# A perceiver layer with routed experts: softmax division spread by DMA, router operations merged, narrow expert blocks that hold the activations still

### Which function is being tuned?

```python
x = x + xattn(layernorm(x), ctx_768, ctx_768, ...)   # softmax(q k^T / sqrt(32)) v, then @ Wo + bo
x = x + attn(layernorm(x), ...)                      # value width 0: adds zeros
# mixture of experts on xn = layernorm(x):
logits = xn @ router_w + router_b                    # 8 experts
keep   = top_k(logits, 2)
gating = softmax(where(keep, logits, -1e30))
h = relu(xn @ w1[e] + b1[e])                         # hidden size 2048
y = h @ w2[e] + b2[e]
x = x + sum_e gating[:, e] * y_e
```

### What was edited?

Four parts. (1) After each of the first seven batches the reciprocals go to a scratch tensor in memory and come back by four broadcast loads, and GpSimd multiplies them in; the last batch keeps the matmuls. (2) Router operations that ran once per tile of tokens run once on all four. (3) In a narrow block the second layer holds the activations as the stationary operand and streams w2's 512 columns in three passes; the outputs lie in rows at once, so nothing is turned. VectorE's sums and ScalarE's gating run as before in both bodies (the sums' result is unused in a narrow block). (4) The narrow body stands first in the branch, and the turned outputs use banks 0 and 1 in place of 4 and 5.

```diff
+            def spread(b):                                   # on SyncE's queue, at s == 1 of the next batch
+                sp.wait_ge(pv_free, frees(b, STEPS))
+                sp.dma_start(rinv_dram, rinv_t[:]).then_inc(rinv_stored, 16)
+                sp.wait_ge(rinv_stored, 16 * (b + 1))
+                by_head = rinv_dram.rearrange("(h g i) q -> h i g q", h=2, i=2)
+                for i in range(2):
+                    for h in range(2):
+                        to = HALF * i + HD * h
+                        sp.dma_start(rinv_by_dim[to:to + HD], by_head[h:h + 1, i].broadcast_to([HD, GROUPS, NQ])
+                                     ).then_inc(rinv_loaded, 16)
...
+            def normalise(b):                                # on GpSimd, at s == 2 of the next batch
...
+                pool.wait_ge(pv_taken, b + 2)
+                pool.wait_ge(rinv_loaded, 64 * (b + 1))
+                nc.gpsimd.tensor_tensor(ot_raw[:, :, tokens], ot_raw[:, :, tokens], rinv_by_dim[:],
+                                        ALU.mult).then_inc(scaled, 1)
...
-            def spread(b):                                   # on TensorE, at s == 0 of the next batch
-                pe.wait_ge(pv_free, frees(b, STEPS))
-                for g in range(GROUPS):
-                    last = pe.matmul(ps[:, PV_BANK, 2 * P + g * NQ:2 * P + (g + 1) * NQ], pick[:, g, :], rinv_t[:],
-                                     start=True, stop=True)
-                last.then_inc(spread_ready, 1)
...
-            for t in range(TT):
-                last = nc.vector.tensor_scalar(is_first[:, t, :], expert_no[:], top_atf[:, t, 0:1], None, ALU.is_equal)
-            step(last)
-            for t in range(TT):
-                last = nc.vector.scalar_tensor_tensor(out=keep[:, t, :], in0=expert_no[:], scalar=top_atf[:, t, 1:2],
-                                                      in1=is_first[:, t, :], op0=ALU.is_equal, op1=ALU.add)
+            step(nc.vector.tensor_tensor(is_top[:], experts, both_tops, ALU.is_equal))
+            nc.vector.tensor_tensor(keep[:], is_top[:, :, 0, :], is_top[:, :, 1, :], ALU.add).then_inc(keep_ready, 1)
...
+            def outputs_by_rows(b, c):
+
+                g, i = c // 4, c % 4
+                pe.wait_ge(w2_split, pieces_done(b, g, i // PIECE))
+                pe.wait_ge(h_split, HT * b + c + 1)
+                if c == 0:
+                    pe.wait_ge(y_summed, KD * b + KD)
+                    pe.wait_ge(y_taken[0], y_taken_by(b))
+                last = three_pass(pe, ps[:, 0, :], h_mix[:, c % 4, 0, 0:P], h_mix[:, c % 4, 1, 0:P], w_hi[g % 2][:, 1, i, :],
+                                  w_lo[g % 2][:, 1, i, :], c == 0, c == HT - 1)
+                if c == HT - 1:
+                    last.then_inc(y_product, KD)
...
                 hidden(b + 1, 0)
-                turn_outputs(b)
+                if n == BLOCK:
+                    turn_outputs(b)
+                else:
+                    pe.wait_ge(y_product, KD * (b + 1))
+                    pe.sem_inc(y_turned, BT)
                 hidden(b + 1, 1)

             with pe.Fori(0, blocks) as b:
-                is_wide = pe.value_load(wide[0:1, bass.ds(b, 1)], min_val=0, max_val=1)
-                with pe.If(is_wide > 0):
+                is_narrow = pe.value_load(narrow[0:1, bass.ds(b, 1)], min_val=0, max_val=1)
+                with pe.If(is_narrow > 0):
+                    block(b, P)
+                with pe.Else():
                     block(b, BLOCK)
-                with pe.Else():
-                    block(b, P)
```

More of the change, by code:

```diff
@@ L94, in bass_perceiver_layer_kernel @@
     q_dram = nc.dram_tensor("q_scratch", (D, T), F32, kind="Internal").ap()
+    rinv_dram = nc.dram_tensor("rinv_scratch", (2 * STEPS, NQ), F32, kind="Internal").ap()
     xn_dram = nc.dram_tensor("xn_scratch", (T, D), F32, kind="Internal").ap()
@@ L133, in bass_perceiver_layer_kernel @@
         rinv_t = sb("rinv_t", [2 * STEPS, NQ], F32)
+        rinv_by_dim = sb("rinv_by_dim", [P, GROUPS, NQ], F32)
         fold = sb("fold", [P, NQ], F32)
@@ L261, in bass_perceiver_layer_kernel @@
         negtop = sb("negtop", [P, TT], F32, moe)
-        is_first = sb("is_first", [P, TT, E], F32, moe)
+        is_top = sb("is_top", [P, TT, 2, E], F32, moe)
         keep = sb("keep", [P, TT, E], F32, moe)
@@ L282, in bass_perceiver_layer_kernel @@
         base = sb("base", [P, TABLE], F32, moe)
-        owned = sb("owned", [P, TABLE, E], F32, moe)
-        owned_n = sb("owned_n", [P, TABLE, E], F32, moe)
         left = sb("left", [P, TABLE], F32, moe)
         left2 = sb("left2", [P, TABLE], F32, moe)
-        wide = sb("wide", [P, TABLE], I32, moe)
+        narrow = sb("narrow", [P, TABLE], I32, moe)
         table_f = sb("table_f", [P, TABLE + 1], F32, moe)
@@ L318, in bass_perceiver_layer_kernel @@
         pv_free, spread_ready = sem("pv_free"), sem("spread_ready")
+        rinv_stored, rinv_loaded, scaled = sem("rinv_stored"), sem("rinv_loaded"), sem("scaled")
         pt_ready, pt_high, pt_split = sem("pt_ready"), sem("pt_high"), sem("pt_split")
@@ L332, in bass_perceiver_layer_kernel @@
         lanes_cleared, b2_high, b2_split, b2_product = sem("lanes_cleared"), sem("b2_high"), sem("b2_split"), sem("b2_product")
-        wide_ready = sem("wide_ready")
+        narrow_ready = sem("narrow_ready")
         counts_product, table_ready, keep_ready = sem("counts_product"), sem("table_ready"), sem("keep_ready")
@@ L364, in frees @@
         def frees(b, s):
-            return 1 + (STEPS + 1) * b + s
+            return 1 + STEPS * b + s
         def value_units_done(b, s):
@@ L468, in _, with batch @@
             sp.wait_ge(q_stored, 16)
-            def batch(b, last):
+            def spread(b):
[8 more added lines that the diff above has]
+                                     ).then_inc(rinv_loaded, 16)
+            def batch(b, last, first=False):
                 for s in range(STEPS):
@@ L474, in batch @@
                         load_queries(b + 1)
+                    if s == 1 and not first:
+                        spread(b - 1)
                     if not (last and s + 2 >= CHUNKS):
@@ L481, in batch @@
                         load_ctx(nb, (s + 2) % CHUNKS, s % 2)
-            with sp.Fori(0, B - 1) as b:
+            batch(0, False, True)
+            with sp.Fori(1, B - 1) as b:
                 batch(b, False)
@@ L598, in _, with batch @@
             split_ctx(CHUNKS + 1, 0, 16 * (CHUNKS // 2 + 1), UNIT0[CHUNKS - 1])
-            def batch(b, last):
+            def normalise(b):
+                tokens = slice(b * NQ, (b + 1) * NQ) if isinstance(b, int) else bass.ds(b * NQ, NQ)
+                pool.wait_ge(pv_taken, b + 2)
+                pool.wait_ge(rinv_loaded, 64 * (b + 1))
+                nc.gpsimd.tensor_tensor(ot_raw[:, :, tokens], ot_raw[:, :, tokens], rinv_by_dim[:],
+                                        ALU.mult).then_inc(scaled, 1)
+            def batch(b, last, first=False):
                 for s in range(STEPS):
+                    if s == 2 and not first:
+                        normalise(b - 1)
                     if not (last and s + 1 >= CHUNKS):
@@ L611, in batch @@
                         place_queries(b + 1, s // 2)
-            with pool.Fori(0, B - 1) as b:
+            batch(0, False, True)
+            with pool.Fori(1, B - 1) as b:
                 batch(b, False)
@@ L794, in step @@
                 if last and s == CHUNKS - 1:
-                    act.wait_ge(pv_free, frees(B - 1, 0))
+                    act.wait_ge(scaled, B - 1)
                     context_high(slice(0, TILES_BEFORE * P))
@@ L821, in _ @@
             deviations(0)
-            act.wait_ge(pv_free, frees(B, 0))
+            act.wait_ge(pv_free, frees(B, 1))
             context_high(slice(TILES_BEFORE * P, T))
@@ L902, in gate_rows @@
                     act.wait_ge(y_turned, BT * b + u + 1)
-                    nc.scalar.activation(y_gated[0:ROWS[u], u, :], ps[0:ROWS[u], 4 + u, :], ACT.Identity,
+                    nc.scalar.activation(y_gated[0:ROWS[u], u, :], ps[0:ROWS[u], u, :], ACT.Identity,
                                          scale=gate_cur[0:ROWS[u], u:u + 1]).then_inc(y_taken[u], 1)
@@ L1065, in tokens_of, with normalise_last @@
                 return slice(b * NQ, (b + 1) * NQ) if isinstance(b, int) else bass.ds(b * NQ, NQ)
-            def normalise(b, bank=PV_BANK):
+            def normalise_last():
+                b = B - 1
                 dve.wait_ge(pv_taken, b + 2)
-                dve.wait_ge(spread_ready, b + 1)
+                dve.wait_ge(spread_ready, 1)
                 nc.vector.tensor_tensor(ot_raw[:, :, tokens_of(b)], ot_raw[:, :, tokens_of(b)],
-                                        ps[:, bank, 2 * P:4 * P].rearrange("p (g q) -> p g q", g=GROUPS),
+                                        ps[:, FOLD_BANK, 2 * P:4 * P].rearrange("p (g q) -> p g q", g=GROUPS),
                                         ALU.mult).then_inc(pv_free, 1)
```

(66 more changed lines are left out.)

### Where does the old version spend its time?

One profiled execution on the slowest core, in us unless ns is written; L12 is line 12 of the kernel. 1 busy time (PEld: TensorE's weight loads), 2 busy tenths in 40 slices (PEclk: granted clock), 3 DMA queues, 4 the chain that ended last, 5 costly groups with the idle time before them and its releaser, 6 DMA issues.

```text
span 1150.4 us, 25118 instructions
## 1 busy us (share of the span) xinstructions
PE 1107.4 (96%) x8079; PEld 1068.9 (93%) x8080; DVE 1005.9 (87%) x2292; ACT 730.2 (63%) x1506; POOL 499.4 (43%) x440
## 2 busy tenths in 40 slices
PE   6999999999999999999999999998799999999996
PEld 5899999999999999999999999986799999999995
DVE  7689989989989989898998999988689888988986
ACT  3556565656656565756565666654478777777774
POOL 5555656555647555665666473350011121211211
PEclk9999999999999999999999999999799999999998
DMA  5322121212122121212112211133788877778873
GB/s 189 103 75 66 43 75 41 65 54 62 49 69 61 45 74 41 65 50 65 44 48 67 65 51 35 41 120 146 221 250 262 276 239 232 248 264 275 246 249 109
DMA packets 82111, 137.52 MB, mean 120 GB/s; under 512 B 11560, under 2 KB 36264, under 8 KB 82080
## 3 DMA queue, kind: packets, MB, share of 16 engines
q1 hardware_dynamic: 78544, 129.12, 34.8%
q0 software_dynamic: 3536, 8.00, 3.5%
HBM read 129.96 MB, written 7.14 MB: 119 GB/s over the span
## 4 chain that ended last, share of the span: by engine, by line
PE 83%; DVE 8%; ACT 4%; issue 4%; DVEq 0%; DMA 0%; POOL 0%; SPq 0%; ACTq 0%; POOLq 0%
PE ps L1634 14%; PE ps L426 13%; PE ps L428 12%; PE ps L427 12%; PE ps L1468 8%; PE ps L1526 7%; PE ps L1635 5%; PE ps L1507 4%; PE ps L1508 4%; ACT w_hi L838 1%; DVE mx L1109 1%; PE ps L1480 1%; DVE k_mix L1010 1%; DVE yt L1322 1%; DVE w_lo L1191 1%
## 5 line engine op out<-in xcount | busy, mean ns | idle before, releaser
L565 POOL TENSOR_TENSOR ctx_hi<-ctx_raw,no_query 128x1152 fp32r<-128x1152 f32 x64 | 141.8, 2215 | 280.0 <-PE ps L428 269.2
L780 ACT ACTIVATE probs<-ps,negmax 128x1152 f32<-128x1152 f32 x64 | 78.4, 1225 | 184.4 <-DVE negmax L1112 184.4
L1010 DVE SCALAR_TENSOR_TENSOR k_mix<-ps,bk_sb,k_mix 64x384 fp32r<-64x384 f32 (+1 forms) x256 | 162.2, 634 | 34.0 <-ACT k_mix L740 28.9
L426 PE MATMUL ps<-wv_hi,ctx_hi 128*128 128x256 f32 (+1 forms) x624 | 181.3, 290 | 3.2 <-DVE k_mix L1010 3.0
L569 POOL TENSOR_TENSOR ctx_lo<-ctx_raw,ctx_hi 128x1152 fp32r<-128x1152 f32 x64 | 180.0, 2812 | 5.0
L428 PE MATMUL ps<-wv_hi,ctx_lo 128*128 128x256 f32 (+1 forms) x624 | 175.3, 281 | 0.0
L427 PE MATMUL ps<-wv_lo,ctx_hi 128*128 128x256 f32 (+1 forms) x624 | 174.9, 280 | 0.0
L1634 PE MATMUL ps<-xg_mix,w_hi 128*128 128x320 f32 (+1 forms) x584 | 160.0, 346 | 7.1 <-issue 4.7
L740 ACT ACTIVATE k_mix<-ps,bk_sb 64x384 fp32r<-64x384 f32 (+1 forms) x256 | 150.9, 589 | 25.0 <-PE ps L428 20.5
L1634 PE MATMUL ps<-h_mix,w_hi 128*128 128x256 f32 (+1 forms) x576 | 155.1, 345 | 1.6 <-DVE h_mix L1306 1.3
L1635 PE MATMUL ps<-h_mix,w_lo 128*128 128x128 f32 (+1 forms) x576 | 132.1, 229 | 3.2 <-issue 3.2
(11 more groups left out here) (228 smaller groups left out, 2728.5 us busy)
## 6 DMA issues: line engine op xcount, KB each, us to landing
w_raw<-in_w_dram SPq DMA_DIRECT2D x76, 1024.0 KB, 5.5
ctx_raw<-in_ctx_t_dram SPq DMA_DIRECT2D x48, 576.0 KB, 3.8
ctx_raw<-in_ctx_t_dram SPq DMA_DIRECT2D x16, 673.5 KB, 4.1
out_dram<-acc POOLq DMA_DIRECT2D x2, 1024.0 KB, 10.9
q_both<-q_scratch SPq DMA_DIRECT2D x14, 128.0 KB, 2.9
x<-in_x_dram SPq DMA_DIRECT2D x4, 256.0 KB, 3.2
wq_raw<-in_wq_dram SPq DMA_DIRECT2D x1, 1024.0 KB, 6.5
q_scratch<-q_out SPq DMA_DIRECT2D x1, 1024.0 KB, 6.5
```

What stands on the lines that cost most here:

```text
L426: pe.matmul(acc_ap, a_hi, b_hi, start=start, stop=False)
L565: nc.gpsimd.tensor_tensor(ctx_hi[slot][:, :, 0:n], ctx_raw[slot][:, :, 0:n], no_query[:].rearrange("p (o i) -> p o i", o=1).broadcast_to([ ...
L1010: last = nc.vector.scalar_tensor_tensor(out=k_mix[other, 2 * a + i, cols], in0=ps[rows, bank, 0:m], scalar=bk_sb[rows, a:a + 1], in1=k_mix ...
```

### What were the times without the change?

| what | value |
|---|---|
| time, median of 3 | 1151.25 us |
| the profiled execution | 1152.15 us, span 1150.4 us |
| busy share of the span | PE 96%, PEld 93%, DVE 87%, ACT 63%, POOL 43% |
| blocks in the loop | 4 wide, 5 narrow (256 and 320 second-layer matmuls of 320 and 256 columns) |
| stretch 840 to 880 us | PE 39.33 of 40.00, DVE 36.56, ACT 31.78, granted clock 1.00, DMA share 0.85 |
| stretch 815 to 820 us | PE 1.81 of 5.00, granted clock 0.50 |
| router groups, four operations each | L1205 0.39 us, L1217 0.63 us, L1220 0.64 us, L1236 0.63 us |
| DVE normalise in a batch (L1071) | 0.42 us |

### What was predicted before the run?

TensorE was taken to bound both changed stages, with VectorE becoming the limit in narrow blocks. Attention 7, router 1.4, narrow blocks 9 and body order 3 sum to 20.4 us, giving 1131 us, range 1120 to 1142.

### Did it help?

Faster: a run takes 1.7% less time than it did.

The changed kernel takes 1133.07 us (median of 4 runs, 1131.86 to 1133.24) against 1151.61 us on the same chip; the ratio is 0.9826, with a 95% interval from 0.9811 to 0.9840. It is faster, by 18.5 us. The kernel before took 1150 to 1156 us beside the later runs, so these are compared by their ratios to it as well.

A forecast was written before the change was run, and what follows sets the result against it.

The forecast's parts named there:

- Attention, forecast 7 us: In attention: TensorE runs without a gap, so removing eight spreading matmuls, 1.10 us for each of seven batches, saves about 7 us.
- Router, forecast 1.4 us: Between logits and first block: four groups of 0.39 to 0.64 us become one or two operations each, saving about 1.4 us.
- Narrow blocks, forecast 1.8 us each, 9 us in all: Five narrow blocks: TensorE saves 4 us each, but VectorE limits at about 31 us against 33.5 us; 1.8 us each counted.
- The weight loads, feared as a limit: In the blocks: loads already busy 0.8 of the time might not follow the shorter rounds, so the end would move less.
- The order of the bodies, forecast 3 us: At the first block: narrow body first shrinks gaps of 4.67 and 3.19 us; first wide block then jumps; 3 us net.
- the price of the jump: At the first wide block: with the narrow body first, gaps from jumping to the wide body, 8 us at full cost.
- The way to a slower kernel: Spreading loads delay context loads 3 us a batch, wide jump costs 8 us, VectorE eats narrow gain: about 1156 us; slower 0.02.
- The price of a matmul of 512 columns: Narrow second layer: six such matmuls took 1.40 us, so three take 0.70 us a tile, against 0.90 us for four pairs.

### Why was the prediction right, and where single steps were not?

The kernel got faster for two main reasons: attention lost TensorE work that lay wholly on its path, and narrow blocks got a shorter second layer. Undoing the spreading alone made the changed kernel 6.6 us slower (1139.69 against 1133.07 us), and undoing the three passes alone made it 11.2 us slower (1144.31 us). The merged router operations give 1.35 us by the traces; they were not undone alone. Forecast was 1131 us with a range of 1120 to 1142 us; 1133.07 us was measured. That the sum came out so near is in part luck: the order of the bodies was counted at 3 us and gave nothing, attention gave 8.4 us instead of 7 us, and narrow blocks gave 9.7 to 11.5 us instead of 9 us, about half of it at the start of the loop, which the forecast did not count.

**Attention, forecast 7 us: right.** The step was that TensorE has no gap there, so seven times 1.10 us of matmuls come off the end (7.7 us, which was rounded down). TensorE folds each batch's reciprocals before they are spread. From the first folding to the last, the kernel before takes 617.1 us and the changed one 608.7 us, in five further traces of kernels that spread by transfers 608.7 to 608.8 us, and 617.2 us with the matmuls and VectorE's product put back: 1.2 us a batch, 8.4 us. The replacement on the transfer queue and GpSimd cost nothing visible: the loads land in 1.9 us, and GpSimd still idles for 255.4 us waiting for TensorE.

**Router, forecast 1.4 us: right.** The four groups fell from 2.29 to 0.80 us of VectorE time, and the way from the turned logits to the products that gather the first block's rows from 7.64 to 6.29 us, 1.35 us.

**Narrow blocks, forecast 1.8 us each, 9 us in all: the mechanism was right, its size differed by stage.** The step was that TensorE gets 4 us a block shorter but VectorE's unchanged work becomes the limit at about 31 us a block. The same narrow block in the kernel before and in the changed one (windows view: window, length, then busy us and instructions of TensorE, its weight loads, VectorE, ScalarE and GpSimd, granted clock, DMA share, GB/s):

```profile
971.43:1005.86 34.43, 33.66 (x282) 32.17 (x282) 31.51 (x70) 27.04 (x53) 5.83 (x4) 1.00 0.82 260
```

```profile
956.11:989.60 33.49, 30.18 (x195) 26.15 (x194) 31.28 (x70) 26.74 (x53) 5.71 (x4) 1.00 0.88 272
```

VectorE's work was well sized: it is busy for 31.28 us in such a block. The block takes 33.49 us all the same. VectorE also idles for 2.2 us, mostly around the block's end, where it waits for ScalarE, which in turn waits for VectorE, up to 1.46 us at once (timeline of VectorE in the changed kernel):

```profile
975.90 1.23 DVE L1217 TENSOR_TENSOR w_lo<-w_raw,w_hi 128x1024 fp32r<-128x1024 f32 x1 [0.38 <-ACT w_hi L865]
...
977.12 1.68 DVE L1343 TENSOR_REDUCE yt<-ps 128x160 f32<-128x320 f32 x4
...
980.85 0.32 DVE L1321 TENSOR_TENSOR h_sum<-ps,h_part 128x160 f32<-128x160 f32 x1 [0.45 <-ACT h_part L908]
981.79 1.23 DVE L1209 TENSOR_TENSOR w_lo<-w_raw,w_hi 128x1024 fp32r<-128x1024 f32 x1 [0.62 <-ACT w_hi L857]
```

I had added up the limiting engine's work and left out its waits. The other end was mis-sized too: a steady narrow block took 34.4 to 35.0 us before, not 33.5 us. In all, a steady block gained 0.9 to 1.4 us. The weight loads, feared as a limit, were busy for 0.93 of such a block before (32.17 of 34.43 us), not 0.8, and fell to 0.78 (26.15 of 33.49 us), so they held nothing up that shows. The test was to cut 4 us of VectorE's work a block (half of w2's low part): narrow blocks fell from 33.5 to about 32 us, wide ones by 0.2 to 0.5 us from 36.9 us, and the kernel took 1124.24 us. So VectorE's side is the limit of narrow blocks and nearly none of wide ones, but ScalarE's high parts come close behind it: VectorE's two kinds of waits for them rose from 20.1 to 37.6 us between 842 and 1120 us. The 1.68 us of sums in that timeline are of no use in a narrow block and stand right ahead of a TensorE wait of 0.88 us; leaving them out was not tried.

What made up for the small steady gain is the start of the loop. TensorE looks up the rows of a block once ahead of the loop and then in each block at its fifth tile; from the first of these searches to the third it works through the first block and four tiles of the second, all narrow. With the body order held fixed, the three passes shorten this way by 6.1 us (54.72 to 48.59 us) with the wide body in front and by 6.5 us (56.27 to 49.81 us) with the narrow one. At the steady 1.4 us a block, one and a quarter blocks explain 1.8 us of that.

The cause of the other 4.3 to 4.7 us is known in part only. TensorE's gaps without a recorded wait were shorter with the three passes, 4.17 against 5.89 us with the wide body in front and 5.09 against 5.56 us with the narrow one, each in a single trace. And part of TensorE's work runs at the lower clock level: at the granted clock of 0.50 one tile's first and second layer took 3.41 us with four pairs (819.40 to 822.81 us in the kernel before) and 2.99 us with three passes (801.62 to 804.61 us after), so 0.42 us a tile instead of the 0.1 us that VectorE lets through. But the lower level does not always reach the end. With the narrow body in front, from the first search to the second, these are the changed kernel, the one with the matmul spreading put back, and the one with the four pairs put back:

```profile
798.88:810.60 11.72, 11.10 (x63) 10.03 (x61) 11.25 (x27) 7.16 (x16) 1.34 (x1) 0.74 0.87 227
```

```profile
803.62:815.27 11.65, 8.93 (x62) 7.50 (x61) 11.53 (x27) 7.32 (x17) 1.35 (x1) 1.00 0.84 240
```

```profile
798.92:812.91 13.99, 12.57 (x83) 12.22 (x81) 13.56 (x31) 8.21 (x18) 1.34 (x1) 0.76 0.92 237
```

With the three passes it is 11.7 us at a mean clock of 0.74 as at 1.00, and VectorE is busy for nearly all of it; with the four pairs it is 2.3 us more at 0.76. So what the lower clock costs depends on how long the second layer is, and how the remainder splits between the gaps and the clock was not isolated.

**The order of the bodies, forecast 3 us: wrong.** The step was that the gaps of 4.67 and 3.19 us at the first block shrink with the narrow body in front. They went, but a gap of 5.09 us came at that block's end, followed by the lower clock (windows view, 838 to 845 us, then 845 to 850 us, kernel after):

```profile
838.00:845.00 7.00, 6.92 (x33) 6.42 (x34) 3.33 (x7) 3.58 (x8) 1.37 (x1) 0.67 0.80 192
845.00:850.00 5.00, 4.17 (x32) 3.53 (x31) 4.88 (x15) 3.15 (x7) 0.00 (x0) 1.00 0.59 208
```

I had expected the price of the jump at the first wide block, where no gap appears; the gap stands where TensorE first leaves the narrow body, over the wide one. With the wide body back in front the kernel took 1130.43 us, a ratio of 0.9811 to the kernel before, against 0.9826 and 0.9810 measured for the changed kernel: the order gives nothing that can be measured. The other banks for the turned outputs, the second half of this part, were never changed alone. Why TensorE stands still there is not settled; that it is the first pass of code is inferred from no such gap coming back in later blocks.

**The way to a slower kernel** needed the loads for the spreading to hold up the context loads. Nothing of it is seen: with one exception of 10.7 us at the start, which the kernel before has with 10.8 us, GpSimd never waits for a context transfer in the list of attention's waits.

The price of a matmul of 512 columns was taken as 0.23 us, from six that took 1.40 us; three passes of it measured 0.69 us. The Trainium skill, "TensorE: Matmul & The Clock Gate", section "Back-to-back issue gap", gives about N / 2.4 + 2.5 ns for the gap of a single, isolated matmul at the full clock, 216 ns for 512 columns by that page; the matmuls here stand in a stream, and at 0.23 us each they come within 7% of it.

The waits put into narrow blocks, up to 0.88 us each and 3.3 us a block, leave the granted clock at 1.00, while the gap of 5.09 us is followed by 0.67. The Trainium skill, "TensorE: Matmul & The Clock Gate", section "Loop structure matters more than you think", has the clock hang on whether the loop keeps matmuls back to back or leaves long waits between them; with these waits and this gap the traces agree. They do not show what made the clock fall where the loop begins: there the changed kernel averaged 0.74 after waits of at most 1.9 us.

### What carries over to other kernels?

When an engine is relieved, the new limit is the next engine's work plus its own waits at the seams of the loop: add both before sizing the gain, and compare busy time and idle time of one iteration (here 31.3 us of work in 33.5 us). The same saving is worth different amounts in different stretches: here 0.1 us a tile in steady blocks where VectorE leads, and 0.3 us a tile (6.1 to 6.5 us over twenty) at the start of the loop with its gaps and its lower clock. Moving a branch body moved the gaps here and gave nothing that can be measured; measure both orders before counting on one.

### What was unexpected of the hardware?

- TensorE's first pass through the two bodies shows gaps without a wait in the records, and the place moves with the order: 4.67 and 3.19 us in the kernel before, 3.97 and 1.92 us or 3.10 and 1.07 us in two further kernels with the wide body in front, one gap of 4.89 to 6.22 us in five traces with the narrow body in front, at the end of the first block. The first wide block shows none in either order.
- The start of the kernel varies by 3.8 us between traces (first folding at 150.8 to 154.6 us), as much as a small change gives; the distance from the first folding to the last repeats within 0.1 us (608.7 and 608.8 us).
- The lower clock level falls on different work in traces of kernels with the same instructions there. The 32 products that gather the first block's rows took 4.61 us in five traces of kernels with the change and 6.29 us in the one with the matmul spreading put back, which then went through the first tiles of the loop at a granted clock of 1.00, where the changed kernel averaged 0.74.
